# Boundary masks of a row-tile pair made one step ahead, at both ends of a TensorE step

## The edit

The masks of a group were all made at the end of the step that closes it, two or four in a row. Now a step makes the two masks of the pair that is scanned in the next step: one at its very start and one at its very end. On ScalarE the first copy comes after the first adjacency pass of the step, the second after `save_emb`. `ge_s` gets eight slots for four, `cut` four for eight. In `lists`, two parts of `S` are made ahead of the wait for the lists where it was one.

```diff
-        ge_s = sb("ge_s", [P, MOST, E2], F16)
+        ge_s = sb("ge_s", [P, 2 * MOST, E2], F16)
...
-        cut = sb("cut", [P, 2 * MOST, EDGES], BF16)
+        cut = sb("cut", [P, 4, EDGES], BF16)
...
             def save_cut(t):
                 act.wait_ge(cut_made, t + 1)
-                wait(act, scanned, t - 2 * MOST + 1)
-                act.activation(cut[:, t % (2 * MOST), :], back_ps[:, 0:EDGES], ACT.Copy).then_inc(cut_saved, 1)
+                wait(act, scanned, t - 3)
+                act.activation(cut[:, t % 4, :], back_ps[:, 0:EDGES], ACT.Copy).then_inc(cut_saved, 1)
...
             # ScalarE, step(s)
-                squares(((0, 0), (0, 1)), not late)
+                nexts = back(s + 1)
+                squares(((0, 0),), not late)
+                for p in nexts:
+                    save_cut(p * 2)
+                squares(((0, 1),), not late)
...
-                for t in cuts[:1]:
-                    save_cut(t)
                 if es:
                     save_emb(es[0])
-                for t in cuts[1:]:
-                    save_cut(t)
+                for p in nexts:
+                    save_cut(p * 2 + 1)
...
             # VectorE, spans(g) and lists(s)
-                wait(dve, cut_made, t0)
+                wait(dve, cut_made, t0 + n - 2 * MOST)
...
                 fill()
+                fill()
                 if g is not None:
...
             # TensorE
-            def cuts(g):
-                t0, n = span(g)
-                for u in range(n):
-                    wait(pe, cut_saved, t0 + u)
-                    if u == 0:
-                        wait(pe, back_saved, 2 * sum(len(back(s)) for s in range(GROUP_PAIRS[g][-1] + 1)))
-                    for lo, hi in ((0, 512), (512, EDGES)):
-                        ...
-                    ins.then_inc(cut_made, 1)
+            def cuts(p, u):
+                t = p * 2 + u
+                pe.wait_ge(spans_made, GROUP_OF[p] + 1)
+                wait(pe, cut_saved, t)
+                for lo, hi in ((0, 512), (512, EDGES)):
+                    pe.matmul(back_ps[:, lo:hi], cut_w[:, 0, :], ge_s[:, t % (2 * MOST), lo + 2:hi + 2], start=True, stop=False)
+                    ins = pe.matmul(back_ps[:, lo:hi], cut_w[:, 1, :], ge_s[:, t % (2 * MOST), lo + 1:hi + 1], start=False, stop=True)
+                ins.then_inc(cut_made, 1)
...
             def step(s):
+                for p in back(s + 1):
+                    cuts(p, 0)
                 if ps:
                     turn_gathered(ps[0], 0)
...
                 if ps:
-                    pe.wait_ge(cut_saved, min(T, sum(span(f)[1] for f in range(len(GROUPED)) if GROUP_PAIRS[f][-1] < s)))
+                    pe.wait_ge(cut_saved, min(2 * (ps[0] + 1) + len(back(s + 1)), T))
                     turn_back(ps[0], 0)
...
                 if ps:
                     pick_ends(ps[0], 1)
+                for p in back(s + 1):
+                    cuts(p, 1)
...
-                if g is not None:
-                    cuts(g)
```

More of the change, by code:

```diff
@@ L535, in step @@
                 ps, rs, es = back(s), back(s - 1), back(s - 2)
-                cuts = range(*(lambda t0, n: (t0, t0 + n))(*span(closes(s)))) if closes(s) is not None else ()
-                squares(((0, 0), (0, 1)), not late)
+                nexts = back(s + 1)
[3 more added lines that the diff above has]
+                squares(((0, 1),), not late)
                 if ps:
@@ L665, in scan_max @@
                 wait(dve, back_made, t)
-                dve.tensor_tensor_scan(scan[:, :], cut[:, t % (2 * MOST), :], gt_ps[:, 0:EDGES], 0.0, ALU.add, ALU.max).then_inc(scanned, 1)
+                dve.tensor_tensor_scan(scan[:, :], cut[:, t % 4, :], gt_ps[:, 0:EDGES], 0.0, ALU.add, ALU.max).then_inc(scanned, 1)
             def row_ends(p, u, part):
@@ L803, in spans @@
                 for u in range(n):
-                    ins = dve.tensor_scalar(ge_s[:, u, 2:E2], iota_e[:, :], start[:, t0 + u:t0 + u + 1], None, ALU.is_ge)
+                    ins = dve.tensor_scalar(ge_s[:, (t0 + u) % (2 * MOST), 2:E2], iota_e[:, :], start[:, t0 + u:t0 + u + 1], None, ALU.is_ge)
                     if u < n - 1:
@@ L1085, in pick_ends @@
                 ins.then_inc(seg_made, 1)
-            def cuts(g):
-                t0, n = span(g)
-                for u in range(n):
-                    wait(pe, cut_saved, t0 + u)
-                    if u == 0:
-                        wait(pe, back_saved, 2 * sum(len(back(s)) for s in range(GROUP_PAIRS[g][-1] + 1)))
-                    for lo, hi in ((0, 512), (512, EDGES)):
-                        pe.matmul(back_ps[:, lo:hi], cut_w[:, 0, :], ge_s[:, u, lo + 2:hi + 2], start=True, stop=False)
-                        ins = pe.matmul(back_ps[:, lo:hi], cut_w[:, 1, :], ge_s[:, u, lo + 1:hi + 1], start=False, stop=True)
-                    ins.then_inc(cut_made, 1)
+            def cuts(p, u):
[6 more added lines that the diff above has]
+                ins.then_inc(cut_made, 1)
             def turn_h1(e):
@@ L1130, in fill_lists @@
                         edges = slice(2 + b * P, 2 + (b + 1) * P)
-                        pe.matmul(list_ps[:, at:at + 19], ge_s[:, u, edges], V[:, t0 + u, 0:19], start=True, stop=False)
-                        ins = pe.matmul(list_ps[:, at:at + 19], ge_s[:, u, edges], NV[:, u, 0:19], start=False, stop=True)
+                        pe.matmul(list_ps[:, at:at + 19], ge_s[:, (t0 + u) % (2 * MOST), edges], V[:, t0 + u, 0:19], start=True, stop=False)
+                        ins = pe.matmul(list_ps[:, at:at + 19], ge_s[:, (t0 + u) % (2 * MOST), edges], NV[:, u, 0:19], start=False, stop=True)
                 ins.then_inc(lists_made, 1)
```

## The program it belongs to

```python
h = relu(layernorm(x))
x = x + max over the neighbours of each row of h      # adj[i, j] != 0
h = relu(layernorm(x))
e_new = h @ W.T
e = leaky_relu(e_new @ a1 + (e_new @ a2).T); e = where(adj > 0, e, -9e16)
x = x + relu(softmax(e) @ e_new)
```

## The kernel as it stood

| | before |
|---|---|
| median of 3 executions | 497.26 us |
| lowest and highest | 493.58 and 500.06 us |
| the profiled execution | 495.97 us |
| span of its records | 494.1 us |
| TensorE / VectorE / ScalarE / GpSimd busy | 333.0 / 326.1 / 330.8 / 266.3 us |
| mean granted TensorE clock | 0.901 |
| `cut` copies (line 506) | 32 x 703 ns, 22.5 us |

### Profiler output for the unedited kernel

How to read it: one execution, slowest core, us unless ns; L and a number is a source line. 1 busy time by engine, 2 the same in 40 slices (tenths; PEclk the granted TensorE clock), 3 DMA queues, 4 the chain that set the end, 5 groups by cost and what they waited for, 6 DMA issues and landing times.

```text
span 494.1 us, 8471 instructions
## 1 busy us (share of the span) xinstructions
PE 333.0 (67%) x2607; PEld 280.9 (57%) x2607; DVE 326.1 (66%) x1395; ACT 330.8 (67%) x503; POOL 266.3 (54%) x280
## 2 busy tenths in 40 slices
PE   0146677767978878698867763576667665767763
PEld 0134466556857767487666652465656564666653
DVE  4894666776887878878798752356555564656554
ACT  1977697795977889688332344477687677667662
POOL 0004440373737637374677603777777777777750
PEclk9987799999998999999887996589898899888898
DMA  8999999799897979977122201222222222222220
GB/s 305 367 394 424 411 342 414 270 357 411 303 392 286 367 268 376 384 282 165 49 59 66 60 22 43 56 60 63 66 64 67 63 66 65 65 65 63 62 60 17
DMA packets 30846, 95.37 MB, mean 193 GB/s; under 512 B 10768, under 2 KB 17040, under 8 KB 22608
## 3 DMA queue, kind: packets, MB, share of 16 engines
q1 hardware_dynamic: 21968, 76.64, 40.3%
q0 software_dynamic: 8832, 18.18, 14.2%
HBM read 88.47 MB, written 6.32 MB: 192 GB/s over the span
## 4 chain that ended last, share of the span: by engine, by line
POOL 27%; PE 26%; DVE 20%; issue 15%; ACT 7%; DMA 4%; DVEq 0%; POOLq 0%; SPq 0%
POOL G L440 27%; PE seg_ps L1084 6%; PE front_ps L1055 6%; DVE scan L666 3%; PE gt_ps L1068 3%; ACT cut L506 2%; PE back_ps L1074 2%; PE back_ps L1095 2%; DVE ge_s L804 2%; PE back_ps L1096 2%; DMA X<-in_x_dram 2%; ACT scanT L500 2%; ACT H L482 1%; DMA G<-h_rows,idx 1%; PE list_ps L1131 1%
## 5 line engine op out<-in xcount | busy, mean ns | idle before, releaser
L440 POOL DMA_INDIRECT G<-h_rows,idx x129 | 123.6, 958 | 145.9 <-DVE idx L846 109.3
L440 POOL DMA_INDIRECT G<-e_rows,idx x138 | 133.6, 968 | 63.2 <-issue 41.8
L470 ACT ACTIVATE mask<-adj_in,minus_off 128x2048 bf16<-128x2048 int32 x64 | 127.6, 1995 | 8.7 <-DMA adj_in<-in_adj_dram 8.6
L1055 PE MATMUL front_ps<-mask,code_w 128*128 128x256 bf16 x512 | 69.6, 296 | 0.0
L666 DVE TENSOR_TENSOR_SCAN scan<-cut,gt_ps 128x640 f32<-128x640 bf16 x32 | 47.5, 1484 | 29.6 <-PE gt_ps L1068 29.3
L1055 PEld LDWEIGHTS front_ps<-mask,code_w 128*128 128x128 bf16 x512 | 54.5, 106 | 10.1
L582 ACT ACTIVATE adj_in<-gt_ps 128x640 f32<-128x640 f32 x32 | 22.5, 703 | 51.7 <-PE gt_ps L1195 51.4
L500 ACT ACTIVATE scanT<-back_ps 128x640 f32<-128x640 f32 x32 | 22.3, 698 | 49.0 <-PE back_ps L1074 49.0
L1084 PE MATMUL seg_ps<-scanT,S 128*128 128x128 f32 x320 | 45.7, 293 | 9.0 <-ACT scanT L500 9.0
L1204 PE MATMUL seg_ps<-G,adj_in 128*128 128x128 f32 x320 | 47.9, 304 | 1.6 <-ACT adj_in L582 1.6
L1084 PEld LDWEIGHTS seg_ps<-scanT,S 128*128 128x128 f32 x320 | 40.4, 201 | 11.6 <-ACT scanT L500 11.4
(11 more groups left out here) (156 smaller groups left out, 727.7 us busy)
## 6 DMA issues: line engine op xcount, KB each, us to landing
adj_in<-in_adj_dram SPq DMA_DIRECT2D x64, 1024.0 KB, 7.9
G<-e_rows,idx POOLq DMA_INDIRECT x138, 2.5
e_rows<-EN SPq DMA_DIRECT2D x16, 130.0 KB, 3.4
G<-h_rows,idx POOLq DMA_INDIRECT x129, 5.1
X<-in_x_dram SPq DMA_DIRECT2D x4, 512.0 KB, 7.9
h_rows<-H SPq DMA_DIRECT2D x4, 512.0 KB, 7.5
out_dram<-O SPq DMA_DIRECT2D x32, 64.0 KB, 1.6
cst<-in_constants_dram SPq DMA_DIRECT2D x1, 996.5 KB, 6.7
```

The source lines that it names most:

```text
L440: pool.indirect_dma_start(out=rows(g, half)[:, b, 0:width], out_offset=None, in_=table, in_offset=bass.IndirectOffsetOnAxis(ap=idx[:, g, k ...
L470: act.activation(mask[:, i % 2, u, h * HALF:(h + 1) * HALF], adj_in[:, u, h * HALF:(h + 1) * HALF], ACT.Square, bias=minus_off[:, :], accu ...
L1055: pe.matmul(keys, code_w[:, k, :], mask[:, i % 2, u, k * GROUPS:(k + 1) * GROUPS], start=False, stop=False)
```

## Forecast, written ahead of the run

The first stage's chain through TensorE, VectorE and the `cut` copies was taken to decide. Masks cost 6 x 0.4 us, the second part of `S` saves 6 x 0.4: no change, 497 us, from 484 to 507.

## Timing with the edit

Run time went up by 1.1%.

The changed kernel took 501.9 us (median of four executions, 501.7 to 502.19) against 496.53 us for the kernel before (four executions, 493.58 to 500.06): a ratio of 1.0106, 95% interval 1.0057 to 1.0156. It is slower, by about one per cent. The profiled executions took 501.98 and 495.97 us, with spans of 500.2 and 494.1 us. Of all executions told in this document one is counted as slow, 504.06 us of the kernel with the second copy first; without it that kernel's median is 499.69 us.

A forecast was written before the change was run, and what follows sets the result against it.

The forecast's parts named there:

- The plain step ends: First stage, steps closing no group: mask copy after adjacency pass, normalising and `save_emb`; turning 3.3 us later, once per group.
- The closing step ends: First stage, steps closing a group: the row of four masks goes, so the turning starts 2.9 us sooner, once per group.
- the way to a slower time: Closing boundary: VectorE, busy with lists, can't use the 2.9 us; 6 x 3.3 gives 517 us; slower by over 2%: 0.17.
- 0.4 for the masks: Both boundaries of a group on the chain: 3.3 us later against 2.9 earlier, net +0.4 us for each of six large groups.
- The two parts of `S`: Second part ahead of the lists hides perhaps 0.4 of VectorE's 1.1 us wait in a closing step, mostly off the chain.

The follow-up runs named there:

- the kernel with the second copy first: Changed kernel with ScalarE's copy of the step's last mask put ahead of normalising and the EN copies; 499.83 us, ratio 1.0113 to the kernel before.

## Review

### Why the prediction was wrong

**What was forecast, and what sets the outcome.** The forecast was no change, 497 us, from 484 to 507. The kernel became slower by 1.06% (501.9 against 496.53 us), inside the range of times but not the way that was forecast. The main cause: the change makes two masks (`cut`, which keeps one row's maximum out of the next) at every step end through one buffer, with the next step's turning (TensorE's transposes of the gathered rows) and its first scan behind both. This is a hand-over: TensorE's products, ScalarE's copy out of the buffer, TensorE's next products. At a plain step end (of a step that closes no group) there was none before, and there the scan now comes 2.5 to 3.1 us later. At the closing step ends, which had a longer hand-over before, the change gives back less than that. With TensorE's turning put ahead of the first mask, so that only turning and scan are taken out from behind the hand-over, the kernel took 486.94 us, 15.0 us less than the changed kernel; its second stage began 11.0 us sooner.

**The plain step ends: right, in kind and nearly in size.** The forecast put the turning 3.3 us later there, by ScalarE's queue: adjacency pass, normalising, EN (the embedded rows), copy. In the trace it starts 3.28 us after the mask products that have taken its old place behind the picking, and the pitches of the scans grew by 2.5, 3.1 and 2.9 us. The copy stands behind just that row of work, with a wait of 2.02 us on TensorE. With the copy moved ahead of normalising and EN the wait fell to 0.89 us and the pitch by 1.0 us; the rest is left to the hand-over itself. This is a wait in two queues that keep their order: the mask's copy stood behind work that was issued before it, and the turning, which needs nothing of the mask, stood behind the mask's products. The Trainium skill, "PSUM — Partial Sum Buffer", section "Engine vs sequencer instructions", says that ScalarE's queue is strictly first in, first out, and that TensorE's matmuls start and complete in program order; this trace agrees, in the 2.02 us for which TensorE stands with the turning behind it in the queue.

The Trainium skill, "Perfetto Trace Analysis", section "Matmuls", advises to rotate independent groups of matmuls through different banks of PSUM, so that one is copied out while the next is made. No run here shows that: the kernel's five tiles there hold 4,096 columns of float32 in each partition, all of it by the Trainium skill, "PSUM — Partial Sum Buffer", section "Specifications (TRN2)".

**The closing step ends: the step that failed.** The forecast took the turning there to start 2.9 us sooner and let all of it count. The turning did start that much sooner: at 178.17 us against 180.89 before in the timelines, though the changed kernel was 0.24 us late at the scan before (170.50 against 170.26). But at this end the pitch of the scans fell by only 1.20 us. VectorE, coming from the lists, was in the keys of the step until 180.74 us and began the scan only then, 1.9 us after the turning had ended. Before, it had stood idle for 0.84 us ahead of this scan, so no more than that was there to win; the other 0.34 us are its wait for the lists, at this end 0.65 us for 0.99. The forecast had named this as the way to a slower time, VectorE busy with lists, but as all or nothing (517 us); it took more than half of the gain.

The other two closing ends of the table gave back 2.6 and 2.4 us, but there the kernel before had run at the lower clock level, with a turning of 1.27 us for 0.72. In the round that both kernels ran at full clock 1.20 us stand against 3.07 at the plain end: 1.87 us lost, where the forecast had 0.4 for the masks and nothing with the part of `S`. Over the three rounds, those with the lower clock included, it is 0.74 us a round (2.82 less 2.08).

**The last steps: left out of the sum.** The forecast counted six groups, each with one plain and one closing end. But steps that scan pairs go on after the one that closes the last group. Two step ends there are plain, no closing end pays for them, and they cost 2.26 and 0.55 us. In the profile this is most of what the first stage lost. At tile 10's scan the changed kernel was 2.2 us ahead (150.25 against 152.43), by early step ends that changed by up to 4.2 us. The three rounds used that up (241.04 against 241.00 at tile 22), at tile 26's scan it was 0.5 us ahead, and at the start of the second stage 3.1 us behind. That the time still lay near 497 us is in part luck: no term of the forecast gives the early 2.2 us, nor what the lower clock cost the kernel before at two closing ends, about 1 us each by an estimate from the pitches (19.51 and 19.36 us against 18.46 at full clock).

**The two parts of `S`: right in size as a wait, too small to help.** The forecast gave 0.4 us a group to the second part of the 0/1 matrix `S` made ahead of VectorE's wait for the lists; it called this mostly off the chain and yet put all of it, 6 x 0.4 = 2.4 us, into the sum. VectorE's wait for the lists in a closing step did fall from 1.1 to 0.8 us on average, but the pitch gained only 0.20 us at two closing ends when compared with the masks moved alone. That kernel took 504.17 us, 2.3 us more than with the part of `S`; how much of this is `S` no run shows, since its profile also had more of the lower clock in the rounds. The part was meant to cancel the loss of the masks; they lost more: 504.17 against 495.71 us with the masks moved alone.

**What stays open.** Of the 6.1 us between the two profiled spans 3.0 lie in the second stage, whose code is unchanged. Whether the four masks in a row brought the lower clock at closing ends of the kernel before, or chance did, is open too: at the one near 180 us it stayed at 1.00. Of the 3.0 us, some 1.7 are at the end of that stage, where TensorE ran its last tile at the lower clock level in this profile and in that of the masks alone, but not in those of the kernel before, of the copy ahead of normalising and of the turning ahead of the mask. In the first two the last product took 2.50 us, in the other three 1.38. Whether the change brings this about or chance does, no run tells apart. The four executions of the changed kernel lie within 0.5 us, those of the kernel before within 6.5, so the measured 1.06% holds a part that isn't the masks' doing as far as shown.

### What to carry to other kernels

Work that is spread evenly over the steps isn't cheaper for that: each new place in an in-order queue puts everything behind it off, also what doesn't need it. Before moving a hand-over to another step end, ask what stands behind it in each queue, and issue the independent, urgent instruction first: here one swap of two lines turned a loss of 1% into a gain of 1.8%. A start that comes sooner on one engine counts only as far as the next engine in the chain stood idle for it: here 0.84 of 2.9 us. And count the step ends one by one, with those after the last round, since gains and losses that nearly cancel in a round leave the ends to decide.

### What the runs showed of the hardware

In the kernel before, TensorE waited for copies at the end of each closing step. It was in use 1.41 of the three microseconds from 205 to 208, at a granted clock of 1.00, and the clock was 0.54 from 208 to 211. From 176 to 179 us it was in use 1.41 us as well, and there the clock stayed at 1.00 until 182. A turning (five products) took 1.27 us at the lower level and 0.72 at the upper.

The lower clock at the very end was not expected. In the changed kernel the granted clock was 1.00 from 488 to 491 us and 0.56 from 491 to 497 us (0.50 in its second half), and the last ten products took 2.50 us, as against 1.38 us for the tile before. TensorE had been in use 1.70 of the three microseconds before. In the kernel with the turning first the clock was 1.00 from 475 to 478 and from 478 to 484 us, and the ten products took 1.38 us at both tiles.
